# Splitting the weight casts, moving the unit gathers behind the first product, and reordering the maxima of the last batches

### What is the reference?

```python
xn = layernorm(x)                                   # x: 32 x 2048 x 1024
q, k, v = (xn @ W_qkv.T) split in three
s = (softmax(q @ k.T / 32) @ v) @ W_out.T           # per sequence
gates = softmax(xn @ gate_W)                        # 8 experts, the top 2 renormalized -> cw
f = xn
for e in range(8):
    f = f + cw[:, e:e+1] * (relu(xn @ W1[e] + b1[e]) @ W2[e] + b2[e])   # 1024 -> 2048 -> 1024
out = x + s * silu(f)
```

### Which lines change?

Each cast of one expert's matrix is issued as eight transfers of an eighth each, with four semaphores instead of two, so that four are under way. From unit 1 on GpSimd waits for the end of a unit's first product (products and activations), and then issues W2 and b2 of that next unit, and tokens, W1 and b1 of the unit after it, back to back. In batches 2 and 3 VectorE reduces all four score maxima ahead of the own rows, and ScalarE takes the exponentials ahead of the own tile's tanh.

```diff
--- before.py
+++ after.py
@@ -161,7 +161,7 @@
         p_set, p_ao, p_aw = sem("p_set"), sem("p_ao"), sem("p_aw")
 
         d_wq, d_wk, d_wv, d_wo, d_gw = (sem(n) for n in ("d_wq", "d_wk", "d_wv", "d_wo", "d_gw"))
-        d_cast = sems("d_cast", 2)
+        d_cast = sems("d_cast", 4)
         d_x = sems("d_x", 4)
         d_xs, d_ss, d_sl, d_x3 = sems("d_xs", 7), sems("d_ss", 2), sems("d_sl", 2), sems("d_x3", 2)
         d_mn, d_m, d_n = sem("d_mn"), sem("d_m"), sem("d_n")
@@ -228,19 +228,20 @@
 
             def cast(i):
 
-                if i >= 2:
-                    g.wait_ge(d_cast[i % 2], 16 * (i // 2))
-                e = i % NE
-                if i < NE:
-                    g.dma_start(out=w1s_d[e * 128:(e + 1) * 128, :].rearrange("p (hc d) -> p hc d", hc=HC),
-                                in_=w1_d[e].rearrange("(hc p) d -> p hc d", p=128)
-                                ).then_inc(d_cast[i % 2], 16)
+
+                if i >= 4:
+                    g.wait_ge(d_cast[i % 4], 16 * (i // 4))
+                e, c = i // 8 % NE, i % 8
+                if i < 8 * NE:
+                    g.dma_start(out=w1s_d[e * 128:(e + 1) * 128, c * DH:(c + 1) * DH],
+                                in_=w1_d[e, c * 128:(c + 1) * 128, :]).then_inc(d_cast[i % 4], 16)
                 else:
-                    g.dma_start(out=w2s_d[e * 128:(e + 1) * 128, :].rearrange("p (hd o) -> p hd o", hd=HIDC),
-                                in_=w2_d[e].rearrange("(hd p) o -> p hd o", p=128)
-                                ).then_inc(d_cast[i % 2], 16)
-
-            for i in range(2 * NE):
+                    g.dma_start(out=w2s_d[e * 128:(e + 1) * 128, c * 2 * H:(c + 1) * 2 * H]
+                                .rearrange("p (hd o) -> p hd o", hd=2),
+                                in_=w2_d[e, c * 256:(c + 1) * 256, :].rearrange("(hd p) o -> p hd o", p=128)
+                                ).then_inc(d_cast[i % 4], 16)
+
+            for i in range(16 * NE):
                 cast(i)
 
 
@@ -275,9 +276,6 @@
                     g.wait_ge(t_s, 4 * QT)
                 elif j == 1:
                     g.wait_ge(t_s, 8 * QT)
-                else:
-                    g.wait_ge(t_m1, HIDC * (j - 1))
-                    g.wait_ge(a_h, HIDC * (j - 1))
                 gather(W1[j % 2][:, :], w1s_d, widx[:, j:j + 1], d_w1[j % 2], last_row)
                 gather(b1g[:, j % 2, :], b1_d, widx[:, j:j + 1], d_b1[j % 2], last_row)
 
@@ -299,18 +297,21 @@
 
             g.wait_ge(v_d, D_ALL)
             g.wait_ge(v_id, 2)
-            g.wait_ge(d_cast[0], 16 * NE)
-            g.wait_ge(d_cast[1], 16 * NE)
+            for k in range(4):
+                g.wait_ge(d_cast[k], 16 * 4 * NE)
             tokens(0)
             hidden_weights(0)
             output_weights(0)
             hidden_weights(1)
             tokens(1)
-            output_weights(1)
-            for j in range(2, NU):
-                tokens(j)
-                hidden_weights(j)
+            for j in range(1, NU):
+
+                g.wait_ge(t_m1, HIDC * j)
+                g.wait_ge(a_h, HIDC * j)
                 output_weights(j)
+                if j < NU - 1:
+                    tokens(j + 1)
+                    hidden_weights(j + 1)
 
 
             for s in range(4):
@@ -880,10 +881,10 @@
                     if qt == 0:
                         s.wait_ge(t_v, 32 * (b + 1))
                     normal(NT + 2 * i + 1, 2 * QT + i, ownf, a_fw)
+                    if qt < QT - 1:
+                        exps(b, qt + 1)
                     s.wait_ge(v_cw, 5 * i + 2)
                     s.activation(own_yA, ownf, AF.Tanh, scale=0.5).then_inc(a_tw, 1)
-                    if qt < QT - 1:
-                        exps(b, qt + 1)
                     if b == 2:
                         if qt == 0:
                             for k in range(4):
@@ -1142,12 +1143,10 @@
                     add_rows(oldf[:, :], old_yA, cwA, i, d_yao, 16 * (i + 1), v_co, 4 * i + 1)
                     add_rows(oldf[:, :], old_yB, cwB, i, d_ybo, 16 * (i + 1), v_co, 4 * i + 2)
                     if qt < QT - 1:
-                        row_max(b, qt + 1, (0, 1))
+                        row_max(b, qt + 1, (0, 1, 2, 3))
                     v.wait_ge(a_fw, i + 1)
                     add_rows(ownf, own_yA, cwA, 2 * QT + i, d_yaw, 16 * (i + 1), v_cw, 5 * i + 1)
                     add_rows(ownf, own_yB, cwB, 2 * QT + i, d_ybw, 16 * (i + 1), v_cw, 5 * i + 2)
-                    if qt < QT - 1:
-                        row_max(b, qt + 1, (2, 3))
 
                     v.wait_ge(a_to, i + 1)
                     v.scalar_tensor_tensor(oldf[:, :], old_yA, 1.0, oldf[:, :], ALU.add,
```

### Where does the old version spend its time?

One profiled execution on the slowest core, in us unless ns is written; L12 is line 12 of the kernel. 1 busy time (PEld: TensorE's weight loads), 2 busy tenths in 40 slices (PEclk: granted clock), 3 DMA queues, 4 the chain that ended last, 5 costly groups with the idle time before them and its releaser, 6 DMA issues.

```text
span 4219.6 us, 61151 instructions; the slowest of 8 cores (4002.6 to 4219.6 us)
## 1 busy us (share of the span) xinstructions
PE 3701.9 (88%) x23602; PEld 2191.3 (52%) x23602; DVE 1198.4 (28%) x2180; ACT 1136.4 (27%) x2355; POOL 736.0 (17%) x654
## 2 busy tenths in 40 slices
PE   5575788999899999999999999999999998889887
PEld 2232344444566666666666666666666644444333
DVE  3222455743111111111111111111111106770677
ACT  2121222333212212221222221221221335553444
POOL 0000000000112112111112111111211004440444
PEclk9787899999999999999999999999999999999998
DMA  9999999930415216125143151512411406770676
GB/s 182 150 160 156 159 173 168 111 79 18 165 51 178 92 46 227 49 59 212 51 151 120 50 215 56 205 60 91 185 46 51 144 7 223 254 234 23 210 239 205
DMA packets 164569, 554.21 MB, mean 131 GB/s; under 512 B 40000, under 2 KB 40256, under 8 KB 159680
## 3 DMA queue, kind: packets, MB, share of 16 engines
q0 software_dynamic: 92768, 322.73, 33.0%
q1 hardware_dynamic: 71520, 227.57, 15.8%
HBM read 978.94 MB, written 204.47 MB: 280 GB/s over the span
## 4 chain that ended last, share of the span: by engine, by line
PE 69%; DMA 13%; DVE 8%; issue 5%; ACT 3%; POOL 2%; another core or an unknown queue 1%; DVEq 0%; SPq 0%; POOLq 0%; ACTq 0%
PE pb L626 26%; PE pb L643 23%; DMA xa<-x 9%; PE pb L560 4%; PE pb L527 4%; PE pb L547 4%; PE pb L601 3%; DVE oldf L1093 2%; DVE r L1093 2%; PE pb L615 2%; DMA r<-y_scr,pos_i 1%; POOL xa L339 1%; ACT r L857 1%; DMA gw_sb<-gw 1%; DVE oldf L1153 1%
## 5 line engine op out<-in xcount | busy, mean ns | idle before, releaser
L643 PE MATMUL pb<-r 128*128 128x512 bf16 x4544 | 994.2, 379 | 0.0
L857 ACT ACTIVATE r<-pb,b1g 128x256 bf16<-128x256 f32 x1136 | 470.9, 472 | 1779.4 <-PE pb L626 1720.5
L643 PEld LDWEIGHTS pb<-r 128*128 128x128 bf16 x4544 | 442.0, 98 | 520.9 <-issue 2.7
L626 PE MATMUL pb<-oldf,r 128*128 128x256 bf16 x4608 | 537.0, 279 | 79.4 <-ACT r L857 79.4
L626 PE MATMUL pb<-xa,r 128*128 128x256 bf16 x4480 | 517.2, 278 | 78.6 <-ACT r L857 78.6
L626 PEld LDWEIGHTS pb<-oldf,r 128*128 128x128 bf16 x4608 | 457.9, 100 | 156.9 <-issue 88.4
L626 PEld LDWEIGHTS pb<-xa,r 128*128 128x128 bf16 x4480 | 444.0, 100 | 153.5 <-issue 87.5
L560 PE MATMUL pb<-r 128*128 128x512 bf16 x2048 | 482.2, 396 | 2.6 <-ACT r L778 2.6
L601 PE MATMUL pb<-r,attnT 128*128 128x512 bf16 x2048 | 462.5, 383 | 4.3 <-ACT attnT L801 4.3
L560 PEld LDWEIGHTS pb<-r 128*128 128x128 bf16 x2048 | 206.2, 102 | 252.6 <-issue 42.9
L601 PEld LDWEIGHTS pb<-r,attnT 128*128 128x128 bf16 x2048 | 200.3, 99 | 240.1 <-issue 14.4
(11 more groups left out here) (150 smaller groups left out, 2647.6 us busy)
## 6 DMA issues: line engine op xcount, KB each, us to landing
y_scr<-r SPq DMA_DIRECT2D x142, 512.0 KB
xa<-x SPq DMA_DIRECT2D x128, 512.0 KB
w1s<-w POOLq DMA_DIRECT2D x8, 4096.0 KB, 94.6
w2s<-w POOLq DMA_DIRECT2D x8, 4096.0 KB, 102.0
out<-xa SPq DMA_DIRECT2D x64, 512.0 KB, 3.2
s_scr<-s_sb SPq DMA_DIRECT2D x32, 256.0 KB, 10.1
s_sb<-s_scr SPq DMA_DIRECT2D x32, 256.0 KB
xn_scr<-xntm SPq DMA_DIRECT2D x31, 256.0 KB, 21.4
```

The source lines that it names most:

```text
L626: o = t.matmul(pb[hd % 4 // 2][:, (hd % 2) * UT:(hd % 2 + 1) * UT], W1[j % 2][:, hc * DH + hd * 128:hc * DH + (hd + 1) * 128], xT[j % 2][: ...
L643: o = t.matmul(pb[4 + 2 * ti + half][:, :], hbuf[:, hd, ti * 128:(ti + 1) * 128], W2[j % 2][:, hd * H + half * 512:hd * H + (half + 1) * 512],
L857: s.activation(hbuf[:, hd, :], pb[hd % 4 // 2][:, (hd % 2) * UT:(hd % 2 + 1) * UT], AF.Relu, bias=b1g[:, j % 2, hd:hd + 1]).then_inc(a_h, 1)
```

### How fast was the old version?

| | |
|---|---|
| measured times | 4227.07 us median of 3 (4220.27 to 4561.81) |
| profiled execution | 4221.14 us; span of its slowest core, core 1: 4219.6 us |
| spans of cores 0, 2, 3 | 4176.9, 4009.4, 4115.3 us |
| spans of cores 4 to 7 | 4009.7, 4003.8, 4015.9, 4002.6 us |
| mean granted TensorE clock | 0.961 (core 1) to 0.970 (core 7) |
| TensorE, VectorE, ScalarE, GpSimd busy on core 1 | 88%, 28%, 27%, 17% |
| shares of core 1's chain that ended last | TensorE 69%, DMA 13% (loads of x 9%), VectorE 8% |

### What was expected?

The slowest core was taken to set the time, losing it in the expert stage, with VectorE as the loop in the last two batches. 4,220 - 208 - 35 = 3,977 us; predicted 3,975 us, range 3,905 to 4,060.

### Did it help?

New time over old: 0.9389, so faster.

The changed kernel is faster: the ratio of its time to the kernel before is 0.9389, 95% interval 0.9347 to 0.9431. Two of its four timed executions were disturbed, so that the median of all four, 4010.97 us, says less than the two undisturbed ones, 3963.9 and 3965.2 us, which stand against 4218.4 to 4227.1 us before. All eight cores now end within 18 us of each other (3944.7 to 3962.3 us), where they were 217 us apart.

The account below looks back on a forecast made before the run.

Parts of the forecast that it names:

- The expert stage: First-product activations on the slow cores 0, 1 and 3: they fall back to the others, about 4,010 us, minus 208 us.
- The stall keeps company with these gathers: Expert stage, first product: ScalarE stops just while GpSimd issues the next gathers; why only some cores suffer was left open.
- The strongest way to no gain: Expert stage: the stall belongs to those cores, moves into the second product, and only the last batches gain: 4,185 us.
- the four banks that the prediction gave VectorE as slack: After the first product's last activation, where gathers are now issued: VectorE has four banks of slack; no separate size.
- Batches 2 and 3: VectorE's loop in the last two batches: filled 0.99 us wait, about 1.1 us in each of 31 steps, minus 35 us.
- The casts: Casts of expert matrices: same bytes, same order, loads of x still wait among them; zero, give or take 30 us.
- Two large gathers together at a change of expert: Expert stage, where the expert changes: two large gathers now start together, which may cost a few microseconds each.

### Why was the prediction right?

The prediction was 3,975 us; the changed kernel took 3963.9 us where its profile was taken. Main cause: before, GpSimd issued four gathers in a row inside each unit's first product, and on one die the semaphore that tells ScalarE of a finished pair of blocks then rose 0.6 to 3.2 us late (medians of its four cores), where 0.01 us is usual. The two-bank loop between the two engines absorbs 0.6 us of that (0.2 us of waits in all on core 2) and not 3.2 us (158.0 us in 68 waits on core 1). Moving the gathers behind the product, and nothing else, brought the kernel from 4175 to 4225 us to 4015 to 4020 us and left no wait of TensorE for ScalarE.

- **The expert stage, forecast at -208 us, measured at -203.7 us.** The step was that the slow cores fall back to the others, read from the gap between two cores. It held. The loss on core 1 was 158.0 us of waits and 48.0 us of products that ran longer, in part at the lower clock; the prediction named only the waits, and took the rest in with the gap.
- **"The stall keeps company with these gathers": right, and now narrower.** With the two token gathers alone inside the first product, at their old moment or earlier, and with those of W2 and b2 alone, no such stall came, though at their old moment they still made ScalarE 0.6 to 0.7 us late on two cores. With W2, b2 and two gathers of b1 that usually move nothing, it came back: 168.8 us in 68 waits, 4229.6 us. So the tokens need not be in the row; what counted in these runs is its length, though W2 and b2 led it both times.
- **The strongest way to no gain named half of what happened.** It said that the stall belongs to the cores and moves into the second product, at 4,185 us. The delay did move: with the gathers moved alone, VectorE on a late die took 55 evictions listed as released from outside, one of them after 5.66 us in place of 2.76. But the four banks that the prediction gave VectorE as slack absorbed it, and TensorE was busy 1896 of 1900 us. The whole change has the delay too, on three cores of one die. The change hides it and does not remove it, and not always in full: in one unit of core 3 TensorE lost some 9 us while VectorE waited 14.83 us.
- **Batches 2 and 3, forecast at -35 us, measured at -29.5 us on core 4** (863.0 to 833.5 us) and -33.7 us between the slowest cores. The reason held too: 1.02 us a step (18.88 to 17.86 us), against 1.1 forecast. The exponentials came some 4 us earlier behind the old rows, against 2.5 forecast, but the length of the step was set by VectorE's own work, and only its filled wait of 0.99 us was won.
- **The casts, forecast at zero, give or take 30 us: mis-sized by about 25 us, inside that margin.** The failed step was that the same bytes in the same order leave the loads of x waiting as long. The expert stage began at 1096.0 us on the mean of the eight cores before, at 1095.6 us with the gathers alone moved, and at 1071.2 us with the whole change, whose third part acts only later; the casts are what is left to explain it, though they were not run alone. On core 1 the last load of x was issued 24.7 us earlier (694.7 to 670.0 us), while the first cast of W2 went out 23.5 us later (440.0 to 463.5 us). With four half-megabyte pieces under way instead of two of 4 MB, the casts came later and the loads that TensorE waited for sooner. How the DMA engines came to share differently was not measured.
- **Two large gathers together at a change of expert: a few microseconds in all.** On core 4, which never stalled, the stage went from 2046.3 to 2049.4 us.

### What carries over to other kernels?

A delay costs what the loop that it hits has no slack for: place bursts of GpSimd's gathers where the engine that evicts has banks to spare, and keep them out of a tight two-bank exchange. Here a semaphore 0.6 us late cost nothing in the two-bank exchange, one 3.2 us late cost a wait of 2.4 us, and one 2.5 us late cost nothing with four banks. When cores with the same program differ by 5%, compare a late and an early core stage by stage first; their gap was the gain here almost to the microsecond. A background transfer with time to spare may be worth cutting into small pieces with few under way: here the loads on the path ended 24.7 us sooner, in one setting that was not run alone.

### What did the runs show of the hardware?

Four indirect gathers issued in a row by GpSimd (about 1.25 us apart) delayed the rise of the semaphore by which TensorE tells another engine of the same core that it is done, mostly by 0.5 to 3.2 us, on all four cores of one die and hardly on the other: cores 0 to 3 in the profiled execution before, cores 4 to 7 of another chip, cores 0 to 3 of a third job. In the first and the third the four cores had the same four delays, 0.6, 2.3, 3.0 and 3.2 us, dealt out in another order. Turning the sequences by four cores did not move the delay to the other die. Whoever waited was hit: ScalarE in the first product, VectorE in the second, where single rises came 9.8 and 12.1 us late. The waiting engine itself was prompt, within 0.1 us of the rise. Two gathers in the middle of the first product made 0.6 to 0.7 us on two cores of a die; two at its start made nothing regular, in executions in which four made at most 1.1 us on two cores. What in the chip delays the rise, why one die, and what three gathers do stays open.
